# Grouping the products with the values in an attention and mixture-of-experts kernel

## The diff under test

The pairs are put together otherwise for the products with the values. In local units they were issued one by one, and are now issued in groups of 2, 2, 2 and 1 in each half of seven pairs. In causal units groups were of 2, 2 and 1 in every five pairs; now they are five groups of two in each half of ten pairs. There are eight buffers of exponentials for four. The first product of a place `c` in a half starts the accumulation, where all products of a half's first group did before. The last group of the last unit is issued in step 0 of the experts' blocks, where the last two groups were issued in steps 0 and 1.

```diff
-PROBS = 4
+PROBS = 8
@@
-CHAIN = {"values": (0, 1), "copy": 1, "turn": 3, ...
+CHAIN = {"values": (0,), "copy": 1, "turn": 3, ...
@@
+LOCAL_GROUPS = (2, 2, 2, 1)
+CAUSAL_GROUPS = (2, 2, 2, 2, 2)
+
+
+def grouped(halves, pairs, sizes):
+    return [tuple(range(pairs * half + sum(sizes[:i]), pairs * half + sum(sizes[:i + 1]))) for half in range(halves) for i in range(len(sizes))]
+
+
 def values_of(kind):
 
     if kind == LOCAL:
-        return [(k,) for k in range(14)]
-    return [tuple(5 * g + k for k in ks) for g in range(4) for ks in ((0, 1), (2, 3), (4,))]
+        return grouped(2, 7, LOCAL_GROUPS)
+    return grouped(2, 10, CAUSAL_GROUPS)
@@ def times_v(u, n):
+                begun = set()
                 for gs, j, q0, width, col, r, slot in work:
                     g, c, h = gs // 2, 2 * (gs % 2) + r, head(gs, r)
                     first = VHEAD * h + (VPAD if g % 2 == 0 else 0)
                     last = nc.tensor.matmul(o_ps[c * VHEAD:(c + 1) * VHEAD, q0:q0 + width], v_aug[u % 2][:, j, first:first + VHEAD],
-                                            probs[:, slot, r * T + col:r * T + col + width], start=(within == 0), stop=False,
-                                            skip_group_check=True)
+                                            probs[:, slot, r * T + col:r * T + col + width], start=(within == 0 and c not in begun),
+                                            stop=False, skip_group_check=True)
+                    begun.add(c)
                 last.then_inc(pv_done, 1)
@@ tail
-                    times_v(LAST, len(VALUES[CAUSAL]) - 2 + m)
+                    times_v(LAST, len(VALUES[CAUSAL]) - 1 + m)
```

More of the change, by code:

```diff
@@ L107 @@
 LAST = UNITS - 1
-CHAIN = {"values": (0, 1), "copy": 1, "turn": 3, "on": 5, "out": 7, "moments": 8, "variances": 10, "root": 11, "apply": 12, "xf": 14,
+CHAIN = {"values": (0,), "copy": 1, "turn": 3, "on": 5, "out": 7, "moments": 8, "variances": 10, "root": 11, "apply": 12, "xf": 14,
          "logits": 16, "copy_rows": 17, "choose": 18, "gap": 20, "rank": 20, "place": 20, "weigh": 22, "plan": 24, "send": 24, "tails": 28}
```

## The program it belongs to

```python
# layer 1: local attention, window of 128 keys behind the query
q, k, v = split(x @ w_qkv.T)
scores = einsum('bhtd,bhsd->bhts', q, k) * 8 ** -0.5
allowed = (j <= i) & (j >= i - 128)
out = einsum('bhts,bhsd->bhtd', softmax(where(allowed, scores, -inf)), v)
x = layernorm(x + out @ w_out.T)

# layer 2: causal attention, then the experts
h = layer_norm(x, ln1_g, ln1_b)
q, k, v = split(h @ w_qkv)
scores = einsum('bhqd,bhkd->bhqk', q, k) * 8 ** -0.5       # where k <= q
x_resid = x + einsum('bhqk,bkhd->bqhd', softmax(scores), v) @ w_o
moe_in = layer_norm(x_resid, ln2_g, ln2_b)
top_w, top_i = top_k(softmax(moe_in @ w_gate), 2)
for e in range(8):
    out += gate_e * (gelu(moe_in @ w1[e] + b1[e]) @ w2[e] + b2[e])
x = layernorm(x + out + x_resid)
```

## Where the time went without the edit

| | |
|---|---|
| time, median of 3 runs | 763.76 us (757.85 to 768.12) |
| profiled execution, its own time | 760.87 us |
| profiled execution, span | 759.1 us |
| TensorE matmul busy | 627.7 us (83%) |
| VectorE busy | 565.8 us (75%) |
| ScalarE busy | 463.0 us (61%) |
| GpSimd busy | 420.9 us (55%) |
| products with the values (L1502), busy | 161.0 us, 2048 instructions |
| share of the chain that ended last: TensorE, VectorE | 49%, 16% |

### Its profile

How to read it: one execution, slowest core, us unless ns; L and a number is a source line. 1 busy time by engine, 2 the same in 40 slices (tenths; PEclk the granted TensorE clock), 3 DMA queues, 4 the chain that set the end, 5 groups by cost and what they waited for, 6 DMA issues and landing times.

```text
span 759.1 us, 20439 instructions
## 1 busy us (share of the span) xinstructions
PE 627.7 (83%) x7679; PEld 386.6 (51%) x7679; DVE 565.8 (75%) x1265; ACT 463.0 (61%) x774; POOL 420.9 (55%) x646
## 2 busy tenths in 40 slices
PE   3568998999988788998889888889677996999960
PEld 1333544544544443444444434444226996999950
DVE  2565786888878889898989888988633775566656
ACT  3046775777766476767676767666763573456534
POOL 5026666667765454244647464757755545555753
PEclk9569998999999999999999999999978998899985
DMA  6744843754652627263536363621221223222645
GB/s 199 188 122 98 196 140 60 196 143 105 137 149 53 165 77 149 85 118 106 138 104 140 106 139 89 155 63 26 62 60 43 68 61 88 72 68 75 138 94 166
DMA packets 59004, 84.31 MB, mean 111 GB/s; under 512 B 7848, under 2 KB 48272, under 8 KB 55836
## 3 DMA queue, kind: packets, MB, share of 16 engines
q1 hardware_dynamic: 52284, 68.78, 35.9%
q0 software_dynamic: 6336, 13.71, 7.6%
q10 hardware_dynamic: 288, 0.52, 0.2%
HBM read 43.55 MB, written 37.17 MB: 106 GB/s over the span
## 4 chain that ended last, share of the span: by engine, by line
PE 49%; DVE 16%; issue 9%; DMA 8%; ACT 8%; POOL 4%; SPq 3%; another core or an unknown queue 1%; POOLq 0%; ACTq 0%; DVEq 0%
PE side_ps L1502 10%; PE pair_ps L1651 8%; PE pair_ps L1663 8%; ACT probs L762 5%; PE pair_ps L1425 5%; DMA arena<-parts_dram 5%; DVE row_max L938 4%; PE pair_ps L1523 4%; DVE row_max L940 2%; PE pair_ps L1482 2%; PE side_ps L1562 2%; DMA arena<-shift_t 2%; PE pair_ps L1476 2%; SPq L489 2%; POOL rows_dram L672 2%
## 5 line engine op out<-in xcount | busy, mean ns | idle before, releaser
L762 ACT ACTIVATE probs<-pair_ps 128x1024 f32<-128x1024 f32 x272 | 275.9, 1022 | 125.5 <-PE pair_ps L1425 117.5
L1502 PE MATMUL side_ps<-probs,v_aug 128*32 128x256 f32 (+3 forms) x2048 | 161.0, 410 | 9.1 <-POOL probs L660 4.1
L889 ACT ACTIVATE arena<-pair_ps,arena 128x128 f32<-128x128 f32 x284 | 81.0, 369 | 77.8 <-PE pair_ps L1651 45.8
L647 POOL TENSOR_SCALAR_AFFINE_SELECT probs<-probs 128x512 f32<-128x512 f32 x96 | 61.4, 640 | 112.2 <-ACT probs L762 111.3
L1425 PE MATMUL pair_ps<-arena 50*128 50x256 bf16 (+3 forms) x1024 | 107.2, 285 | 19.5 <-DMA arena<-shift_t 7.1
L929 DVE TENSOR_REDUCE row_max<-pair_ps 128x4 f32<-128x768 f32 x96 | 89.1, 950 | 27.2 <-PE pair_ps L1459 26.7
L713 POOL DMA_INDIRECT outputs_dram<-arena x71 | 70.9, 999 | 66.8 <-DVE arena L1293 35.2
L1651 PE MATMUL pair_ps<-arena 128*128 128x128 f32 x568 | 80.3, 287 | 11.5 <-DVE arena L1282 7.2
L1425 PEld LDWEIGHTS pair_ps<-arena 50*128 50x128 bf16 x1024 | 32.3, 95 | 99.5 <-issue 46.7
L938 DVE TENSOR_REDUCE row_max<-pair_ps 128x2 f32<-128x1024 f32 x64 | 76.7, 1219 | 8.3 <-PE pair_ps L1482 5.9
L1663 PE MATMUL pair_ps<-pack,arena 128*128 x568 | 78.2, 283 | 3.8 <-ACT arena L889 3.2
(11 more groups left out here) (178 smaller groups left out, 1007.6 us busy)
## 6 DMA issues: line engine op xcount, KB each, us to landing
arena<-parts_dram SPq DMA_DIRECT2D x96, 192.0 KB
parts_dram<-parts SPq DMA_DIRECT2D x32, 384.0 KB
parts_dram<-parts SPq DMA_DIRECT2D x32, 256.0 KB
pack<-in_pack SPq DMA_DIRECT2D x8, 578.0 KB, 10.0
arena<-rows_dram SPq DMA_DIRECT2D x71, 65.0 KB
parts_dram<-parts SPq DMA_DIRECT2D x32, 128.0 KB
arena<-parts_dram SPq DMA_DIRECT2D x32, 128.0 KB
resid<-outputs_dram POOLq DMA_DIRECT2D x6, 512.0 KB
```

The lines of the kernel that those rows point to most:

```text
L762: nc.scalar.activation(probs[:, n % PROBS, :], pair_ps[RING_AT["score", n][0]][:, :, :].rearrange("p b t -> p (b t)"), ACT.Exp, scale=SCAL ...
L889: last = nc.scalar.activation(hidden[n % H_DEPTH][:, f * BLK:(f + 1) * BLK], hidden_ps[n % 2][:, f * BLK:(f + 1) * BLK], ACT.Gelu_apprx_ta ...
L1502: last = nc.tensor.matmul(o_ps[c * VHEAD:(c + 1) * VHEAD, q0:q0 + width], v_aug[u % 2][:, j, first:first + VHEAD], probs[:, slot, r * T + ...
```

## Expected

The prediction took TensorE as the engine nearest to full in the attention units, with VectorE as full in causal ones. It put +7 us for causal units and -2 us for local ones on the path, giving 769 us, range 757 to 779.

## Measured

Slower: a run takes 1.6% more time than it did.

| | before | after |
|---|---|---|
| time, median | 761.87 us of 4 runs (757.85 to 768.12) | 772.07 us of 4 runs (771.24 to 772.32) |
| span of the profiled execution | 759.1 us | 770.2 us |
| TensorE matmul busy | 627.7 us | 628.2 us |
| products with the values, busy | 161.0 us | 164.4 us |

The recorded ratio is 1.0161, with a 95% interval of 1.0114 to 1.0207: slower, clear of noise, while the interval leaves open whether by more than 2%. TensorE's busy time over the span hardly moves, and even the products gain only 3.4 us. So sums over the whole span do not explain 10 us; single units do.

A forecast was written before the change was run, and what follows sets the result against it.

The forecast's parts named there:

- the local saving: Local units: 12 bursts become 8, saving TensorE 4 us over 8 units; half on the path, -2 us.
- Uneven places, causal units: Causal units: mixed groups take 768 columns in their busiest places; 1.76 us more a unit, 14 us in eight units.
- Cost of a burst: Products with the values: each burst costs about 0.12 us beyond its columns, 256 columns about 0.44 us.
- What lies on the path, causal: Causal units: of 12 us, 60% put on the path, +7 us, as 36.6 us of TensorE's time there are idle.
- The eight buffers: Buffers of exponentials: give little, as ScalarE hardly waited for products but for scores, 58.4 us in causal units.
- The strongest way to no loss: Bursts spaced evenly every two steps: added columns fall wholly into TensorE's idle time, local saving counts in full; 759 us.

## Afterwards

### Why the prediction was right, and where its steps missed

The forecast was 769 us, slightly slower but within 2%, in a range of 757 to 779; the kernel took 772.07 us for 761.87, a ratio of 1.016 as recorded. The total held, but the loss of 10.2 us is about twice the forecast 5 us above the 763.76 us known then, and two of the steps under it missed: the sign of the local saving, and a cost of grouping in causal units that had no term.

The kernel became slower by two separate losses. With the causal groups alone it took 767.97 us and with the local groups alone 769.54, where the kernel before took 762.01 beside them. In both kinds of unit TensorE waits in steps that grouping left without products: a steady local unit is 0.91 us longer by that. A steady causal unit is 1.44 us longer, 0.88 of it with groups that use the array's four places unevenly.

- **Uneven places, causal units.** The prediction said that groups of two that cross the border of five pairs leave the array's four places uneven, for 1.76 us more in a unit. That held. Bursts of pairs 4 and 5, and of 8 and 9, took 1.42 us where even ones took 1.00, and products of a causal unit kept TensorE busy for 12.36 us, not 11.10. With five even groups of two in place of the uneven ones (pairs 4 and 9 together, local pairs one by one) they took 10.69 us, 1.67 less, and the kernel 764.64 us where the uneven groups had 767.97, a smaller difference than eight units make, as the end of the kernel was shorter with the uneven groups. A burst lasts as long as its busiest place, 768 columns here, while the other places stand idle. The Trainium skill (TensorEngine Tiling (Array Packing), Tiling Modes, Key Properties) says that tiles operate independently; the trace agrees, as pairs 6 and 7, with 512 columns in one half of the places and 384 + 128 in the other, took 1.00 us like any even burst.
- **Cost of a burst.** Predicted 0.12 us for each burst saved. In local units, four bursts fewer took 0.83 us from the products (8.54 to 7.71) but only 0.55 us from TensorE in all, 0.14 us a burst. The size was about right. The Trainium skill (TensorEngine Tiling (Array Packing), Tiling Modes, Key Properties) says that a change of the tiling mode drains the engine. The trace does not contradict that, as two pairs in one burst took 1.01 us and one alone 0.56; how much of the 0.12 us is the drain, no run here shows.
- **What lies on the path, causal.** Predicted: 12 us more work for TensorE in the eight causal units, 60% of it on the path, the rest to vanish in its idle time. The work was about right, 1.39 us a unit, 11 in eight. Over four steady units the unit grew by 1.44 us, so against the kernel before nothing vanished. But two things are in that sum. Between even and uneven groups of two TensorE's work differs by 1.32 us a unit and the unit by 0.88: two thirds of the uneven places' cost lay on the path, near the predicted share. The other 0.56 us a unit came with even groups of two, whose work for TensorE was that of before within 0.06 us: it is idle time, 5.09 us a unit for 4.60, in part behind a step left without products, where TensorE waited 0.76 us for an exponential. The prediction had no term for it. The run with even groups also moved two bursts of a half by one step, so the split between the two parts is not exact.
- **The local saving.** This step failed in sign. Predicted: 4 us less work for TensorE in local units, half of it on the path, 2 us gained. Measured: with the local groups alone the kernel took 769.54 us for 762.01, a recorded ratio of 1.0091. A local unit had 0.55 us less work and took 0.91 us more, as idle time went from 1.95 to 3.41 us. Products of 0.56 us in most steps had been the work that TensorE did while ScalarE (1.02 us an exponential) and VectorE gave back a tile of the ring of three. Put together in every second step or so, the products leave steps between with 0.7 us of work, and TensorE comes too early: waits of 0.47, 0.55 and 0.32 us that the kernel before does not have. Where the first burst was moved back to its old step, the unit took 28.10 us, with waits at other steps that this left bare.
- **The eight buffers.** Predicted to give little. With eight buffers and the local pairs one by one a local unit took 26.58 us, for 26.57 with four; with eight buffers and the causal groups of before a causal unit took 37.86 to 38.86 us, for 37.86 to 38.87. They give and cost nothing there.
- **The strongest way to no loss.** It had the added columns fall wholly into idle time and the local saving count in full (763.76 us less 4 is 760, not the 759 it names). A third of the added columns did vanish, and the local units lost.
- **The sum, and luck.** In the profiled executions the changed kernel stood 17.5 us behind late in unit 14, and 11.1 at the end of the span. Of the 17.5 us, 3.6 stood at the end of unit 0, where kernels with the same local units differ as much; 6.4 us came back in the last unit and the blocks of the experts, where TensorE's granted clock was 1.00 for 0.76 and 0.81 around the last copy. The prediction had no term for that return, and owes its nearness to a local loss in place of a gain, a larger causal loss and this return, which offset each other, and to a time before of 761.87 us in place of the 763.76 us it started from.

### What to carry to other kernels

Before merging small products, add up the columns for each place of the array: here a burst took as long as its busiest place, so groups whose members share the same places are dearer than the same work in groups that fill all four. In a loop where an engine shares a short ring with slower ones, small pieces of work between its requests can be cover and not overhead: here, moving them together saved 0.14 us of TensorE's time for each burst and opened waits of 0.32 to 0.55 us. The busy time of the bottleneck engine fell in the local units and they became slower, so judge such a change by the period of a steady unit and its idle time, not by busy time. And take several units: the causal ones differ by up to 1 us from one to the next, and a single one put the whole 1.37 us of the uneven places' work on the path, where four put two thirds of it there.

### What the runs showed of the hardware

The return at the end goes with the granted clock. Each row is a stretch of 20 us ahead of the last copy of the products, then the 18 us behind it, columns as above (PEclk, the granted clock, is the third figure from the end); first before, then after.

```profile
551.82:571.82 20.00, 17.32 (x154) 7.36 (x155) 7.65 (x38) 12.87 (x18) 10.10 (x20) 0.76 0.25 58
571.82:589.82 18.00, 13.88 (x91) 12.79 (x90) 6.14 (x18) 6.82 (x23) 9.56 (x11) 0.81 0.15 47
```

```profile
567.56:587.56 20.00, 15.96 (x164) 7.98 (x164) 9.68 (x48) 15.25 (x21) 13.72 (x24) 1.00 0.30 68
587.56:605.56 18.00, 15.00 (x128) 14.37 (x129) 9.85 (x33) 8.78 (x31) 9.73 (x11) 1.00 0.16 49
```

Before, TensorE idled up to 2.29 us between bursts there, and then a burst of the usual 1.01 us took 1.86 to the next start, as at 1.2 GHz in place of 2.4:

```profile
552.06 1.93 PE L1502 MATMUL side_ps<-probs,v_aug 128*32 128x384 f32 x16 [2.29 <-POOL probs L660]
```

Both traces with the uneven causal groups kept a clock of 1.00 in the 40 us ahead of the last copy and in the 18 us behind it; all four without them had 0.69 to 0.76 in one of the two stretches ahead and 0.81 to 0.91 behind. In the 40 us ahead, TensorE never idled for longer than 1.48 us in the two, and for up to 2.10 to 2.29 us in the four. The longest idle time does not decide alone: with the local groups alone the clock fell behind one of 1.62 us (0.58 in the 4 us from 545 us on), and a later one of 2.10 us had a burst of 1.07 us behind it, at the full clock. From the last copy to the end of the span it is 182.6 and 181.5 us with the uneven groups, and 186.9 to 189.2 without. That is one trace for each kernel, and no run changed the gaps alone. The same two kernels are also the two that issue one group of products, and not two, among the first blocks of the experts, which no run separates from the longer bursts. That shorter gaps kept the clock is what the rows suggest, and it stays open as a cause.
